# One pick matmul over 256 columns for two tiles, more fetched tiles, and two loads on another queue

**Profiler page.** One profiled execution on the slowest core, in us unless ns is written; L12 is line 12 of the kernel. 1 busy time (PEld: TensorE's weight loads), 2 busy tenths in 40 slices (PEclk: granted clock), 3 DMA queues, 4 the chain that ended last, 5 costly groups with the idle time before them and its releaser, 6 DMA issues.

```text
span 697.5 us, 12647 instructions
## 1 busy us (share of the span) xinstructions
PE 580.3 (83%) x4420; PEld 463.0 (66%) x4420; DVE 240.8 (35%) x491; ACT 247.5 (35%) x488; POOL 409.1 (59%) x419
## 2 busy tenths in 40 slices
PE   1557888979899797998969799696988969998897
PEld 0445666857677475776857587585776847777675
DVE  3333342414224241432415134141422425143255
ACT  3434344324234232433433243232433333242352
POOL 6766675666657466566646647565574656757300
PEclk9969998989999898998989889898997989999899
DMA  7545221111211111111111111111121111111000
GB/s 197 168 138 174 74 67 42 43 51 43 52 45 47 35 48 47 40 51 45 47 36 48 50 32 51 40 50 41 38 52 32 52 43 43 50 39 50 24 1 2
DMA packets 27041, 38.80 MB, mean 56 GB/s; under 512 B 12455, under 2 KB 16504, under 8 KB 26978
## 3 DMA queue, kind: packets, MB, share of 16 engines
q0 software_dynamic: 13280, 27.22, 13.9%
q1 hardware_dynamic: 13698, 10.77, 5.3%
HBM read 37.96 MB, written 0.01 MB: 54 GB/s over the span
## 4 chain that ended last, share of the span: by engine, by line
PE 70%; issue 16%; another core or an unknown queue 5%; ACT 4%; DVE 3%; DMA 1%; SPq 0%; DVEq 0%; ACTq 0%
PE p_hid L668 16%; PE p_hid L670 15%; PE p_hid L669 15%; PE p_prod L735 10%; PE p_group L638 7%; PE p_hid_t L700 2%; ACT emb L351 2%; PE p_group L626 2%; PE p_group L625 2%; DMA w_stage<-w_dense_dram 1%; PE p_group L655 1%; DVE emb_low L469 1%; DVE w_low L460 1%; ACT w_high L339 1%
## 5 line engine op out<-in xcount | busy, mean ns | idle before, releaser
L320 POOL DMA_INDIRECT gathered<-tbl_dram,idx x415 | 408.9, 985 | 249.7 <-issue 103.9
L668 PE MATMUL p_hid<-w_high,emb_high 128*128 128x512 f32 x432 | 194.7, 451 | 1.2 <-issue 1.1
L669 PE MATMUL p_hid<-w_low,emb_high 128*128 128x512 f32 x432 | 179.2, 415 | 0.4 <-issue 0.3
L670 PE MATMUL p_hid<-w_high,emb_low 128*128 128x512 f32 x432 | 178.4, 413 | 0.2 <-issue 0.2
L469 DVE TENSOR_TENSOR emb_low<-p_group,emb_high 128x384 fp32r<-128x384 f32 x144 | 79.1, 557 | 189.4 <-ACT emb L351 131.2
L477 DVE COPY prod<-p_prod 32x216 f32<-32x216 f32 x124 | 47.4, 382 | 232.4 <-ACT prod L370 199.5
L344 ACT ACTIVATE emb_high<-p_group 128x384 fp32r<-128x384 f32 x144 | 71.2, 495 | 154.4 <-remote 86.1
L351 ACT ACTIVATE emb<-p_group 128x384 f32<-128x384 f32 x144 | 124.6, 866 | 0.0
L638 PE MATMUL p_group<-identity,gathered 128*128 128x128 f32 x415 | 81.0, 302 | 42.7 <-issue 16.6
L735 PE MATMUL p_prod<-emb 128*64 128x54 f32 x1984 | 86.1, 231 | 35.6 <-issue 34.5
L735 PEld LDWEIGHTS p_prod<-emb 128*64 128x64 f32 x1984 | 72.0, 143 | 61.8 <-issue 58.4
(11 more groups left out here) (73 smaller groups left out, 382.4 us busy)
## 6 DMA issues: line engine op xcount, KB each, us to landing
fetched<-tbl_dram SPq DMA_DIRECT2D x512, 0.5 KB
w_stage<-w_dense_dram SPq DMA_DIRECT2D x27, 256.0 KB
gathered<-tbl_dram,idx POOLq DMA_INDIRECT x415
pick_ids<-ids_rows_dram SPq DMA_DIRECT2D x13, 62.5 KB
w_stage<-w_pairs_dram SPq DMA_DIRECT2D x3, 252.0 KB
w_stage<-w_dram SPq DMA_DIRECT2D x2, 256.0 KB
w_stage<-tbl_dram SPq DMA_DIRECT2D x2, 250.0 KB
ctx_sb<-ctx_rows_dram SPq DMA_DIRECT2D x16, 13.5 KB
```

What stands on the lines that cost most here:

```text
L320: pool.indirect_dma_start(gathered[:, slot, k, :], None, tables[f], bass.IndirectOffsetOnAxis(ap=idx[:, t, f:f + 1], axis=0),).then_inc(gr ...
L668: nc.tensor.matmul(dst, high, w_high, start=start, stop=False)
L669: nc.tensor.matmul(dst, high, w_low, start=False, stop=False)
L670: return nc.tensor.matmul(dst, low, w_high, start=False, stop=stop)
```

**Starting point.**

| | before |
|---|---|
| time, median of 3 | 701.27 us (694.78 to 701.79) |
| the profiled execution | 699.35 us, span 697.5 us |
| TensorE matmul busy | 580.3 us, 83%, 4420 matmuls |
| VectorE, ScalarE busy | 240.8 us, 247.5 us |
| GpSimd busy | 409.1 us, 59% |
| granted clock of TensorE, mean | 0.914 of full speed |

**Reference program.**

```python
e = jnp.stack([tbl_0[ids[:, 0]], ..., tbl_26[ids[:, 26]]], axis=1)      # [2048, 27, 128]
inter = jnp.einsum('bfd,bgd->bfg', e, e)[:, TRIU_I, TRIU_J]             # 351 pairs
h = jnp.concatenate([e.reshape(2048, -1), inter, dense_ctx], axis=1)    # 3456 + 351 + 16
h = jnp.maximum(h @ W_top1 + b_top1, 0.0)                               # [3823, 512]
h = jnp.maximum(h @ W_top2 + b_top2, 0.0)                               # [512, 256]
y = h @ W_top3                                                          # [256, 1]
```

**Change tried.** One pick now serves tiles t and t+1 (t even, 2 to 12): the compare is made in two halves of 128 columns, and the sixteen matmuls move 256 columns into the fourth part of the PSUM bank as well. ScalarE and VectorE take the second 128 columns out of the bank at once, into next_high, next_low and the other tile's emb. The picked tiles are 2 to 13 in place of 2 to 14. The tiles whose table-25 rows come through SyncE's queue are 4, 6, 9, 11 and 13, issued with no other work between. Context rows and ids are loaded from ScalarE's queue. The stage for weights has five slots in place of four, and the scratch of GpSimd's DMAs 2048 bytes in place of 4096.

```diff
--- before.py
+++ after.py
@@ -57,7 +57,7 @@
...
     WIDE = NF + WRAP
-    STAGES = 4
+    STAGES = 5
...
@@ -66,21 +66,30 @@
...
     PICK_FROM = 2
+    PICK_TO = TILES - 2
     PICK_ROWS = tables[PICKED].shape[0] // PICK_CHUNKS
     assert PICK_ROWS * PICK_CHUNKS == tables[PICKED].shape[0] and PICK_ROWS <= P
-    picked_t = ids_rows.rearrange("(t b) -> t b", b=P)
+    picked_t = ids_rows.rearrange("(t b) -> t b", b=2 * P)
...
     FETCHED = NF - 2
-    FETCH_TILES = [5, 8, 11, 14]
-    FETCH_PARTS = [0, 48, 96, P]
+    FETCH_TILES = [4, 6, 9, 11, 13]
     FETCH_ROWS = tables[FETCHED].shape[0]
...
     def picked_in(t):
-        return PICK_FROM <= t < LAST
-
-    def gathers_in(t, g):
-        return FEATS - (g == GROUPS - 1) * (picked_in(t) + (t in FETCH_TILES))
+        return PICK_FROM <= t < PICK_TO
+
+    def picks_start(t):
+        return picked_in(t) and t % 2 == 0
+
+    def picked_before(t):
+        return picked_in(t) and t % 2 == 1
+
+    def gathered_feats(t, g):
+        if g < GROUPS - 1:
+            return range(FEATS)
+        return [k for k in range(FEATS) if not (g * FEATS + k == PICKED and picked_in(t))
+                and not (g * FEATS + k == FETCHED and t in FETCH_TILES)]
...
@@ -110,13 +119,17 @@
...
-            pick = later("pick", [PICK_ROWS, PICK_CHUNKS, P], F32R)
-            pick_ids = [later(f"pick_ids_{k}", [PICK_ROWS, P], I32) for k in range(2)]
+            pick = later("pick", [PICK_ROWS, PICK_CHUNKS, 2 * P], F32R)
+            pick_ids = later("pick_ids", [PICK_ROWS, 2 * P], I32)
             hid2 = later("hid2", [P, HID2], F32)
+        with nc.sbuf_tensor("y_rows", [TILES, P], F32) as y_rows:
+            pass
         stage_room = sb("stage_room", [P, STAGES, HID1])
...
         fetched = sb("fetched", [P, 2, D])
+        next_high = sb("next_high", [P, P], F32R)
+        next_low = sb("next_low", [P, P], F32R)
         table_row_sb = sb("table_row_sb", [PICK_ROWS, PICK_CHUNKS], I32)
...
@@ -140,7 +153,6 @@
...
         y = sb("y", [P, P])
-        y_rows = sb("y_rows", [TILES, P])
...
@@ -154,7 +166,10 @@
...
         ctx_loaded = [sem(f"ctx_loaded_{k}") for k in range(2)]
-        pick_ids_loaded = [sem(f"pick_ids_loaded_{k}") for k in range(2)]
+        pick_ids_loaded = sem("pick_ids_loaded")
+        next_high_done = sem("next_high_done")
+        next_copied = sem("next_copied")
+        next_low_done = sem("next_low_done")
         y_stored = sem("y_stored")
...
@@ -210,6 +225,12 @@
...
             return p_group[ORDER.index((t, n)) % 2][:, 0:FEATS, :]
+
+        def next_bank_of(t):
+            return p_group[ORDER.index((t, GROUPS - 1)) % 2][:, FEATS, :]
+
+        def feats_in(t, g):
+            return FEATS - 1 if g == GROUPS - 1 and picked_before(t) else FEATS
...
@@ -258,16 +279,12 @@
...
-            def load_ctx(t):
-                wait(sp, ctx_used, t - 1)
-                sp.dma_start(ctx_sb[:, t % 2, :], ctx_t[:, t, :]).then_inc(ctx_loaded[t % 2], 16)
-
-            def fetch_rows(n, part):
+            def fetch_rows(n):
...
                 t = FETCH_TILES[n]
-                if part == 0 and n >= 2:
+                if n >= 2:
                     sp.wait_ge(group_transposed, FETCH_TILES[n - 2] * GROUPS + GROUPS)
-                for b in range(FETCH_PARTS[part], FETCH_PARTS[part + 1], LOADED):
+                for b in range(0, P, LOADED):
                     at = t * P + b
...
@@ -276,11 +293,6 @@
...
-            def load_pick_ids(t):
-                wait(sp, pick_done, t - PICK_FROM - 1)
-                sp.dma_start(pick_ids[t % 2][:], picked_t[t].partition_broadcast(PICK_ROWS)).then_inc(
-                    pick_ids_loaded[t % 2], 16)
-
             sp.dma_start(idx[:, 0:1, :], ids_t[:, 0:1, :]).then_inc(ids_loaded[0], 16)
...
@@ -288,20 +300,16 @@
...
             for t in range(2):
-                load_ctx(t)
+                sp.dma_start(ctx_sb[:, t, :], ctx_t[:, t, :]).then_inc(ctx_loaded[t], 16)
             sp.dma_start(b1_sb[:], b1_t).then_inc(consts_loaded, 16)
...
-            sp.wait_ge(w_low_done, len(STAGED))
-            for t in range(PICK_FROM, TILES):
-                load_ctx(t)
-                if t < LAST:
-                    load_pick_ids(t)
-                if (t - 2) // 3 < len(FETCH_TILES):
-                    fetch_rows((t - 2) // 3, (t - 2) % 3)
+            for n in range(len(FETCH_TILES)):
+                fetch_rows(n)
+
             sp.wait_ge(y_copied, 1)
...
@@ -315,7 +323,7 @@
...
                     wait(pool, group_transposed, t * GROUPS + g - RING + 1)
-                    for k in range(gathers_in(t, g)):
+                    for k in gathered_feats(t, g):
                         f = g * FEATS + k
...
@@ -338,18 +346,37 @@
...
+            def load_ctx(t):
+                act.wait_ge(ctx_used, t - 1)
+                act.dma_start(ctx_sb[:, t % 2, :], ctx_t[:, t, :]).then_inc(ctx_loaded[t % 2], 16)
+
+            def load_pick_ids(t):
+                act.wait_ge(w_low_done, len(STAGED))
+                wait(act, pick_done, t - PICK_FROM)
+                act.dma_start(pick_ids[:], picked_t[t // 2].partition_broadcast(PICK_ROWS)).then_inc(pick_ids_loaded, 16)
+
             def copy_high(t, g):
                 s = t * GROUPS + g
+                n = feats_in(t, g)
                 wait(act, group_used, s - SPLIT + 1)
-                nc.scalar.activation(emb_high[:, s % SPLIT, :, :], bank_of(t, g),
+                nc.scalar.activation(emb_high[:, s % SPLIT, 0:n, :], bank_of(t, g)[:, 0:n, :],
                                      ACT.Copy).then_inc(group_high_done, 1)
+
+            def copy_next(t):
+
+                if t > PICK_FROM:
+                    act.wait_ge(group_used, t * GROUPS)
+                nc.scalar.activation(next_high[:], next_bank_of(t), ACT.Copy).then_inc(next_high_done, 1)
+                act.wait_ge(round_done, t * ROUNDS)
+                nc.scalar.activation(emb[(t + 1) % 2][:, :, PICKED], next_bank_of(t), ACT.Copy).then_inc(next_copied, 1)
...
                 f0 = g * FEATS
-                nc.scalar.activation(emb[t % 2][:, :, f0:f0 + FEATS].rearrange("p b f -> p f b"),
-                                     bank_of(t, g), ACT.Copy).then_inc(group_copied, 1)
+                n = feats_in(t, g)
+                nc.scalar.activation(emb[t % 2][:, :, f0:f0 + n].rearrange("p b f -> p f b"),
+                                     bank_of(t, g)[:, 0:n, :], ACT.Copy).then_inc(group_copied, 1)
...
@@ -362,6 +389,8 @@
...
                     copy_whole(t, g)
+                if g == GROUPS - 1 and picks_start(t):
+                    copy_next(t)
...
@@ -434,6 +463,10 @@
...
                     weight_high(NF + n)
+                if n == 6 and 2 <= t + 1 < TILES:
+                    load_ctx(t + 1)
+                if n == 7 and picks_start(t + 1):
+                    load_pick_ids(t + 1)
             for r in range(ROUNDS):
...
@@ -466,8 +499,14 @@
...
                 dve.wait_ge(group_copied, s + 1)
-                nc.vector.tensor_tensor(emb_low[:, s % SPLIT, :, :], bank_of(t, g),
-                                        emb_high_f32[:, s % SPLIT, :, :], ALU.subtract).then_inc(group_low_done, 1)
+                if g == GROUPS - 1 and picks_start(t):
+                    dve.wait_ge(next_high_done, (t - PICK_FROM) // 2 + 1)
+                    dve.wait_ge(next_copied, (t - PICK_FROM) // 2 + 1)
+                    nc.vector.tensor_tensor(next_low[:], next_bank_of(t), next_high[:].bitcast(F32),
+                                            ALU.subtract).then_inc(next_low_done, 1)
+                n = feats_in(t, g)
+                nc.vector.tensor_tensor(emb_low[:, s % SPLIT, 0:n, :], bank_of(t, g)[:, 0:n, :],
+                                        emb_high_f32[:, s % SPLIT, 0:n, :], ALU.subtract).then_inc(group_low_done, 1)
...
@@ -533,14 +572,15 @@
...
-            def make_pick(t):
-
-                dve.wait_ge(pick_ids_loaded[t % 2], ((t - PICK_FROM) // 2 + 1) * 16)
-                dve.wait_ge(w_low_done, len(STAGED))
-                wait(dve, pick_used, t - PICK_FROM)
+            def make_pick(t, half):
+
+                if half == 0:
+                    dve.wait_ge(pick_ids_loaded, ((t - PICK_FROM) // 2 + 1) * 16)
+                    wait(dve, pick_used, (t - PICK_FROM) // 2)
+                columns = slice(half * P, (half + 1) * P)
                 rows = table_row_sb[:].unsqueeze(2).broadcast_to([PICK_ROWS, PICK_CHUNKS, P])
-                ids_b = pick_ids[t % 2][:].unsqueeze(1).broadcast_to([PICK_ROWS, PICK_CHUNKS, P])
-                nc.vector.tensor_tensor(pick[:], ids_b, rows, ALU.is_equal).then_inc(pick_done, 1)
+                ids_b = pick_ids[:, columns].unsqueeze(1).broadcast_to([PICK_ROWS, PICK_CHUNKS, P])
+                nc.vector.tensor_tensor(pick[:, :, columns], ids_b, rows, ALU.is_equal).then_inc(pick_done, 1)
...
@@ -586,8 +626,8 @@
...
                     layer3(t - 2)
-                if n == 4 and PICK_FROM <= t < LAST:
```

(24 more changed lines are left out.)

**Outcome.** The kernel now needs 1.8% more time.

The changed kernel takes 713.4 us (median of 10, 704.4 to 719.9), the kernel before 697.9 us (median of 10, 692.8 to 706.5). The ratio is 1.0184, interval 1.0132 to 1.0236: slower by 1.8%, about 13 us, where 12 us less was forecast. The profiled execution took 717.8 us, some 4 us above the median, so small differences between the two traces are not explained from it.

The account below looks back on a forecast made before the run. TensorE was taken to bound the kernel once the weights are in. From 701 us, 11 us for the double pick and 1 us for gaps were taken off, giving 689 us, between 680 and 697.

Parts of the forecast that it names:

- 11 us off TensorE through the double pick: TensorE's pick: thirteen picks of 22.6 us become six double ones of 11.5 us, leaving about 11 us off TensorE.
- 1 us fewer gaps: TensorE's idle gaps near each tile's end: 112 fewer matmuls may shrink them by 1 to 3 us; 1 us was counted.
- that work taken off TensorE is time saved: TensorE's own stream is on the path, as it is busy 33.8 of 40 us between 450 and 490 us.
- The matmuls were priced rightly: Pick on TensorE: sixteen matmuls over 256 columns, 0.12 us apart, cost 1.9 us for two tiles, against 1.74 for one.
- the new copies: Six tiles: ScalarE gains two small copies and VectorE a subtraction, on engines two thirds idle; no time was charged.
- The strongest way to slower: Deeper weight loading delays first gathers 5 us; halved scratch uses up GpSimd's 94.1 us slack: 706 us; slower-by-over-1% chance 0.06.
- 2 us either way: Kernel start: the fifth weight stage may move it by 2 us either way, as weight loads run beside the first gathers.

**Why the prediction was wrong.**

The forecast was 689 us against 701 before: 11 us off TensorE through the double pick, 1 us fewer gaps, nothing lost elsewhere. The kernel came out 1.8% slower, ratio 1.0184 (1.0132 to 1.0236).

**The main cause is in two parts of about 1% each: rows that came late through SyncE's queue, and the double pick itself, which cost time and saved none.** With everything of the change but the double pick, and the fetched rows moved to tiles 4, 7, 9, 12 and 14, the kernel stands at 0.9982 of the kernel before. The double pick with what it needs, put into that, brings it to 1.0090. Fetching for tiles 4, 6, 9, 11 and 13, as the change does, brings it to 1.0184. Each of the two steps is shown by such a pair of kernels; by what way the double pick loses time is not shown.

**A step that was left out: SyncE's queue.** The forecast had no term for the fetched rows. The queue issues one row each 0.82 us, so a tile's 128 rows take 105 us. The first set was there 26 us before TensorE came to it, but from there to tile 13 TensorE wanted four more sets within 380 us, and the queue needed 419. It issued 640 rows from 87.8 to 615 us without a pause; TensorE stood 11.4 us at tile 11 and 14.0 us at tile 13 for their rows, and its clock in the two windows around them was 0.83 and 0.84 against 0.91 in a steady stretch. With rows fetched for tiles 4, 7, 9, 12 and 14 in their place the waits were gone and the ratio fell by 0.9% (0.2 to 1.6%); the same swap in a kernel with single picks was worth 1.1%. The rate could be read before: 48 rows filled 40 us of the queue, and at that rate its 512 rows fill 420 of the 470 us from 104 to 575 us. The Trainium skill, in "DMA: Bandwidth & Descriptors", section "SWDGE vs HWDGE vs iDMA", counts copies issued from SyncE or ScalarE among those whose descriptors dedicated hardware makes, with faster setup than GpSimd's. No run here issues the same copy both ways; the trace shows only that single rows of 512 bytes still come at one in 0.82 us.

**The step that failed: that work taken off TensorE is time saved.** The matmuls were priced rightly: sixteen over 256 columns took 1.9 us, where two picks over 128 columns took 3.5. But the double pick, with the two copies, the subtraction and the waits that come with it, measured 1.1% more (0.4 to 1.8%) and not 1.6% less, when it was put in with the rows in time. Two signs in the profiled execution look like the saving and are not safe. TensorE was busy 11.5 us less than before, and tile 9's products were 7.1 us ahead. With the same matmuls and the rows fetched for the other tiles it was busy 576.4 us, hardly less than with single picks (576.6 and 581.6 in two traces), and tile 9 came 10.4 us behind. A matmul's own duration is longer at the low clock (0.63 against 0.39 us over 512 columns), so busy time is not work alone.

What in the double pick costs the time is open. The forecast dismissed the new copies since ScalarE and VectorE are two thirds idle. They do stand in a chain: the group's low part, which frees a PSUM bank, now comes after two more copies of 0.33 and 0.41 us and a subtraction of 0.29 us. But in the trace of the double picks with the rows in time no wait of TensorE on a low part comes less than 30 us behind one of the six new subtractions. Behind the first 130 us these waits are 10.5 us, beside 5.2 us with single picks, and 9.4 us with single picks of half the matmuls, which have no new copies. In the changed kernel four of the six picks also waited for their compare, 4.8 us in all, and with the rows in time none did. What differs most is TensorE's gaps that end with no releaser, 68.6 us behind the first 130 with double picks and 50.1 with single ones, in profiled executions of 719.2 and 699.6 us, and the clock, whose mean over all executions was 0.906 and 0.917. As an estimate from these clocks, that is 17 us more at the half rate, which cost about 9 us, as much as the 1.1%. Whether the gaps bring the low clock or both come from the double pick, no run separates. Halving the matmuls of each single pick, with no new copies, gave a ratio of 0.9828, but with times from 679 to 705 us and equal medians, so whether the plain saving is kept could not be decided either. Copies behind the low part in place of ahead of it were not tried.

**The gaps did not follow the number of instructions.** The forecast took 1 us from the gaps at the tiles' ends for some 110 fewer matmuls. They went from 73.4 us before (34.5, 22.3 and 16.6 at the products, hidden transposes and group transposes) to 61.5 us after, but to 82.5 us with the same double picks and the rows in time, and they were 78.5 us with half of each single pick left out.

**The scratch.** The strongest way to slower that was named was that deeper loading and half of the scratch make GpSimd wait. Half of the scratch alone did cost 1.36% (0.8 to 1.9%) in the kernel before, and a quarter of it 1.1%, but not by gathers that came late: TensorE waited 16.7 us for gathered rows, as with the whole scratch (15.8), and GpSimd waited longer only for TensorE. With single picks and the change's fetch the cost did not show (0.9989 without, 0.9982 with it and the fifth stage). By what way it acts stays open. The fifth stage alone measured 0.9931, no loss, so its 2 us either way was fair.

**What to carry to other kernels.**

A queue has a rate, like an engine: before work is moved to it, multiply its cost per issue, read from the trace, by the count, and lay the end of each block beside the time at which it is wanted. Add the blocks up from the queue's start, as a lead that covers one close pair of tiles is used up at the next. And measure a saving on the bound engine alone, apart from what is changed beside it, since a right price of the matmuls did not become time here, and a smaller busy time in one trace was no proof of it.

**What the runs showed of the hardware.**

The same kernel differs between executions by more than the effects in question, and the clock goes with it. Two executions of the changed kernel took 704.4 us at a mean granted clock of 0.920 and 721.5 us at 0.903. A clock that is either 2.4 or 1.2 GHz was low for 0.160 of the first span of 702.6 us, or 112 us, and for 0.194 of the second of 719.7 us, or 140 us; half of that difference, 14 us, is by this estimate most of the 17 us between them. The Trainium skill, in "TensorE: Matmul & The Clock Gate", "Part 1: The HAM clock gate", gives these two rates for a cold and a warm array; the rows of this case agree, since behind the 11.4 us hole matmuls over 512 columns start 0.42 us apart at a granted clock of 0.50 and, 3 us later, 0.23 us apart at 1.00.

The gaps of TensorE that end with no releaser come once per tile, mostly where the first round of pair products and the hidden transposes stand, in every one of these kernels, 56 to 91 us in the three groups together. No run here shows what makes them.

Less scratch for GpSimd's transfers slowed a kernel without making TensorE wait longer for gathered rows (16.7 us with half and 6.8 us with a quarter, 15.8 us with the whole): 707.8 us beside 697.6 with half, 703.9 beside 698.3 with a quarter.
